# Two early loads issued by the scalar engine instead of the sync engine

## The chip, the cores and the metric

The kernel runs on all 8 cores of one Trainium2 chip; each core works on its own 4 of the 32 batches and the cores exchange nothing. The metric is the device time of the slowest core. Engines are named as in the profile: PE (matrix engine, with its weight loads as PEld), DVE (vector), ACT (scalar), POOL (GpSimd) and SP (sync, which here only issues DMAs; its queue is SPq).

## The reference

A two-layer block on `x` (32 x 128 x 256) with a context `ctx` of the same shape, cut to what matters:

```python
x = x + tanh(g_xattn[0]) * retention(layernorm(x), ctx, ctx, Wq, Wk, Wv)      # stage a
x = x + tanh(g_ffn[0])   * moe_8_experts_top2(layernorm(x), Wg, bg, We, be)   # stage b
x = x + tanh(g_xattn[1]) * attention_16_heads(ctx, layernorm(x), ctx, ...)    # stage c
x = x + tanh(g_ffn[1])   * moe_attention(layernorm(x), ...)                   # stage d, e
```

Stage a is the only one that the change touches directly. Its retention is

```python
q = xpos(layernorm(x) @ Wq, scale)       # rotated by position: cos and sin tables
k = xpos(ctx @ Wk, 1 / scale)
v = ctx @ Wv
out = ((q @ k.T) * decay_mask) @ v
```

## The kernel before

All inputs of a core lie in one DRAM tensor `data` and go, column range by column range, into one SBUF tensor `held` of 128 partitions. `LOADS` (line 39) names 18 such ranges; each is one DMA. Those of the first microseconds are

- `x0`: the first batch's x, the identity for transposes (386 columns of 4 bytes, 193 KB)
- `ctx0`: the first batch's transposed context and the key weights `wk0` (768 columns, 384 KB)
- `x1`: the second batch's x and context, the decay mask (640 columns, 320 KB)
- `turn`: the rotation tables of the keys (`turn_k`) and many small weights and biases, the gates among them (346 columns, 173 KB)
- `x2`: the third batch's x and context (512 columns, 256 KB)
- `q`: the query weights `wq0` and the rotation tables of the queries `turn_q` (768 columns, 384 KB)
- `x3` (256 KB) and `v` (the value weights, 256 KB), and after them ten more, the largest of 3072 KB

The order of everything is written out by hand: `SCHEDULE` (line 65) has one list of steps for each engine, such as `a_k.2` (stage a, keys, batch 2), and `run` plays a list in order. Each engine is in order, so a step that waits holds back all steps behind it on that engine. Steps of different engines meet through semaphores; `landed(engine, name)` (line 294) waits until the load that holds `name` has landed completely.

The steps around the change: PE first runs six `idle` steps (24 matmuls on a zero tile), then `a_k.0 a_tr.0 a_k.1 a_k.2 a_tr.1 a_q.0 a_q.1 a_k.3 a_r.0 a_v.0`. `a_k` projects the context to keys (it waits for `ctx0`, `x1`, `x2`, `x3` for batches 0 to 3), `a_tr` transposes the normalised x, `a_q` projects it to queries (`a_q.0` waits for `q`), `a_r` multiplies queries and keys. DVE runs `a_st` (statistics, waits for the batch's x), `a_nm` (normalise), `a_k` (rotates the keys, its first waits for `turn`) and `a_q` (rotates the queries, its first waits for `q`) in the order `... a_st.1 a_ag.1 a_k.0 a_st.2 a_nm.1 a_ag.2 a_k.1 a_st.3 a_q.0 ...`. ACT copies transposed tiles and values out of PSUM; its first such copy is `a_tr.0`, and the first of its steps that reads `turn` is `gates.0`.

Of the kernel before, what the change touches and what calls it, by code (L numbers as in the profile page):

```python
# [38 lines left out]
LOADS = {  # L39
    "ctx0": [("ctxt0", KT * P), ("wk0", KT * D)],  # L40
    "x0": [("x0", D), ("ident", P), ("eps", 2)],
    "v": [("wv0", KT * D)],
    "turn": [("turn_k", 2 * P), ("g", 4), ("bgate", E0), ("bq1", KT), ("bk1", 2 * KT), ("bx", E1 * BX), ("bh", 1), ("wl", E0), ("bl",
        E0), ("wgate", KT * E0), ("scales", 3), ("pick", GH)],
    "q": [("wq0", KT * D), ("turn_q", 2 * P)],
    "x1": [("x1", D), ("ctxt1", KT * P), ("decay", P)],
    "k1": [("wk1", KT * D)],
# [26 lines left out]
        e_s.3 e_mt.2 e_ua.2 e_ub.2 e_ua.3 e_mt.3 d_v.3 e_ub.3 e_v.2 e_o.0 e_o.1 e_v.3 e_o.2 e_b.3 e_o.3  # L74
    """,
    "act": """
        a_tr.0 a_tr.1 a_v.0 we_hi0.0 a_v.1 a_tr.2 gates.0 we_hi1.0 a_tr.3 a_v.2 a_v.3 b_tr.0 b_tr.1 b_hi.0 we_hi2.0 c_k.0 b_e.0
        b_e.1 b_hi.1 we_hi3.0 b_w.0 b_w.1 c_k.1 b_tr.2 b_tr.3 b_hi.2 b_e.2 b_e.3 b_w.2 c_tr.0 b_hi.3 c_k.2 c_q.0 b_w.3 c_tr.1 c_q.1
        c_mt.0 c_p0.0 c_p1.0 c_p2.0 c_p3.0 c_mt.1 c_tr.2 c_q.2 c_p0.1 c_p1.1 c_p2.1 c_p3.1 c_tr.3 c_k.3 c_q.3 c_mt.2 d_tr.0 c_p0.2
        c_p1.2 c_p2.2 c_p3.2 d_e.0 c_mt.3 c_p0.3 d_tr.1 c_p1.3 c_p2.3 c_p3.3 d_q.0 d_e.1 d_k.0 d_tr.2 d_k.1 d_q.1 d_v.0 d_v.1 d_e.2  # L80
# [26 lines left out]
        d_nm.3 d_xb.1 e_z2.0 e_z2.2 d_xb.2 d_xb.3  # L107
    """,
    "sp": """
        in_x0.0 in_ctx0.0 in_x1.0 in_turn.0 in_x2.0 in_q.0 in_x3.0 in_v.0 in_we0.0 in_we1.0 in_q1.0 in_we2.0 in_k1.0 in_vp.0  # L110
        in_we3.0 in_rows.0 in_mix.0 in_c1.0 e_out.0 e_out.1 e_out.2 e_out.3
    """,
}
# [19 lines left out]
def steps(engine):  # L133
    return [(name, int(batch)) for name, batch in (entry.rsplit(".", 1) for entry in SCHEDULE[engine].split())]
# [46 lines left out]
def build(nc, data_in, out):  # L181
    with ExitStack() as stack:
        def sb(name, *shape, dt=F32):
            return stack.enter_context(nc.sbuf_tensor(name, [P, *shape], dt))

        def ring(name, *shape, dt=F32, n=TWO):
            return [sb(f"{name}_{k}", *shape, dt=dt) for k in range(n)]

        held = sb("held", sum(n for _, n in PLACES))
        c = {}  # L190
        at = 0
# [25 lines left out]
        a_v, a_ret = ring("a_v", D, n=NB), ring("a_ret", P)  # L217
# [17 lines left out]
        b_lg, b_left, b_e = ring("b_lg", LG), ring("b_left", LG), ring("b_e", LG)  # L235
# [32 lines left out]
        sem = Semaphores()  # L268
# [25 lines left out]
        def landed(eng, *names):  # L294

            for load in dict.fromkeys(LOAD_OF[name] for name in names):
                eng.wait_ge(sem[f"loaded_{load}"], 16)

        def chosen_by(engine, t, n):

            _, values = nc.values_load_multi_w_load_instructions(  # L301
                d_ix[t % TWO][0:1, 0:n], engines=[engine], min_val=0, max_val=E1 - 1,
                skip_runtime_bounds_check_because="the padding of the logits is below any of them")
            return values

        def expert(index, j):

            return c["wx"][:, bass.ds(index * (3 * KT * D) + j * KT * D, KT * D)]

        def run(eng, engine, step_fn):  # L310
            for s, t in steps(engine):
                step_fn(s, t)

        @block.sync
        def _(sp):
            def load(name):
                at = sum(n for before in list(LOADS)[:list(LOADS).index(name)] for _, n in LOADS[before])
                end = at + sum(n for _, n in LOADS[name])
                sp.dma_start(held[:, at:end], data_in[:, at:end]).then_inc(sem[f"loaded_{name}"], 16)  # L319

            def step(s, t):
                if s == "e_out":
                    sp.wait_ge(sem["e_o.free"], t + 1)
                    sp.dma_start(out[t], e_out[t % TWO][:, :]).then_inc(sem[f"stored_{t % TWO}"], 16)
                else:
                    load(s[3:])

            run(sp, "sp", step)
            for k in range(TWO):
                sp.wait_ge(sem[f"stored_{k}"], 16 * NB // TWO)  # L330

        @block.gpsimd
        def _(pool):
# [5 lines left out]
            def step(s, t):  # L339
# [84 lines left out]
                if s in ("d_c0", "d_c1", "d_c2"):  # L424
# [6 lines left out]
                    plus(d_wx[:, j], d_part[:, :], expert(chosen[t], j)).then_inc(sem[f"{s}_done"], 1)  # L431

            run(pool, "pool", step)

        def d_parts(s, t):
# [5 lines left out]
        def _(act):  # L441
# [25 lines left out]
            def keys(step, s, t, bk, scale):  # L467

                dst = km[s][t % len(km[s])]
                act.wait_ge(sem[f"{step}.full"], t + 1)  # L470
                after(act, f"{s}_u.full", t + 1 - len(km[s]))
                for m in range(KT):
                    for odd in range(2):
                        last = nc.scalar.activation(dst[:, m, odd], psum(step, t)[:, m * P:(m + 1) * P], ACT.Identity,  # L474
                                                    bias=bk[:, odd, m:m + 1], scale=scale[:, odd:odd + 1])
                last.then_inc(sem[f"{step}.free"], 1)

            def queries(step, s, t, bq, scale):
                act.wait_ge(sem[f"{step}.full"], t + 1)
                after(act, f"{s}_u.full", t + 1 - TWO)  # L480
                for m in range(KT):
                    last = nc.scalar.activation(qt[s][t % TWO][:, m], psum(step, t)[:, m * P:(m + 1) * P], ACT.Identity,
                                                bias=bq[:, m:m + 1], scale=scale)
                last.then_inc(sem[f"{step}.free"], 1)

            def step(s, t):
                now = t % TWO
                if s == "gates":
                    landed(act, "g")
                    nc.scalar.activation(tg[:, :], c["g"], ACT.Tanh).then_inc(sem["setup_g"], 1)  # L490
# [81 lines left out]
                if s in ("d_p0", "d_p1", "d_p2"):  # L572
# [7 lines left out]
                    if earlier:  # L580
                        before, at = earlier[-1]
# [8 lines left out]
                if s == "d_v":  # L590
                    if t == 0:
# [5 lines left out]
                                         scale=d_r[now][:, 0:1]).then_inc(sem["d_v.free"], 1)  # L597

            run(act, "act", step)

        @block.vector
# [673 lines left out]
```

## Time and profile before

| what | value |
|---|---|
| time, median of 3 runs | 127.07 us (127.01 to 127.57) |
| the profiled execution's own time | 128.5 us |
| its span (core 1, the slowest) | 126.7 us |
| spans of all cores | 125.5 to 126.7 us |
| PE busy | 116.5 us, 92% |
| DVE busy | 99.4 us, 78% |
| ACT busy | 56.1 us, 44% |
| POOL busy | 38.7 us, 31% |
| moved by the DMA queue of the loads and stores | 10.67 MB |

Times inside the kernel are microseconds from the start of the span of the core named. A load "lands" when its semaphore is complete; that is seen in a profile as the start of the first instruction that waited for it. The profiled execution's time holds 1.8 us that lie outside the span of its slowest core.

### The profile page before, as it was taken

The numbers are of one execution on the slowest core, as the hardware profiler recorded it, in microseconds if no ns is written. First come the engines' busy times: TensorE is split into PE (matmuls) and PEld (weight loads), VectorE is DVE, ScalarE is ACT, GpSimd is POOL, SyncE is SP. The second block draws the span as 40 slices with busy tenths as digits, with TensorE's granted clock in tenths as the row PEclk, the third lists the DMA queues.
The fourth block names the chain that finished last, engine by engine and source line by source line (L and its number), as shares of the span: only waits on it lengthen the run. The fifth ranks groups of instructions, "written<-read, shape, count | busy, mean of one in ns | idle before, by whom it ended". The sixth has DMA issues, their size and how long they took to land.

```text
span 126.7 us, 3590 instructions; the slowest of 8 cores (125.5 to 126.7 us)
## 1 busy us (share of the span) xinstructions
PE 116.5 (92%) x1264; PEld 97.2 (77%) x1264; DVE 99.4 (78%) x321; ACT 56.1 (44%) x152; POOL 38.7 (31%) x77
## 2 busy tenths in 40 slices
PE   6977999999999989999999998899996999979891
PEld 6866998998888768776878877687785988667660
DVE  0345999579989996989895999798897979994671
ACT  4011092375520136110717646364575688539800
POOL 0226789500192016000718601706080001000240
PEclk9999988888999999999999999999999999999999
DMA  3999999999810000000000000000000000000022
GB/s 82 202 278 294 302 321 319 359 349 357 287 59 5 0 3 5 0 0 0 5 5 0 0 5 0 5 3 0 0 5 0 0 5 10 0 0 5 0 83 83
DMA packets 3185, 10.89 MB, mean 86 GB/s; under 512 B 352, under 2 KB 1120, under 8 KB 2912
## 3 DMA queue, kind: packets, MB, share of 16 engines
q1 hardware_dynamic: 3168, 10.67, 27.1%
q8 instruction: 10, 0.16, 0.5%
q14 instruction: 7, 0.06, 0.2%
HBM read 10.14 MB, written 0.52 MB: 84 GB/s over the span
## 4 chain that ended last, share of the span: by engine, by line
PE 65%; DVE 14%; issue 8%; DMA 7%; SPq 2%; DVEq 1%; POOL 1%; ACT 0%
PE bank L950 40%; PE bank L983 7%; DMA held<-data 7%; PE bank L993 6%; PE bank L1010 6%; DVE held L760 3%; PE bank L955 3%; PE bank L1000 2%; SPq L319 2%; PE bank L1123 1%; DVE held L606 1%; DVE b_wt L738 1%; DVE e_ty L788 1%; DVEq L301 1%; DVE e_smx L767 1%
## 5 line engine op out<-in xcount | busy, mean ns | idle before, releaser
L452 ACT ACTIVATE held<-bank 128x512 f32<-128x512 f32 x32 | 16.7, 607 | 11.0 <-PE bank L1000 10.8
L760 DVE SCALAR_TENSOR_TENSOR held<-bank,b_wt,held 128x256 f32<-128x256 f32 x32 | 15.3, 480 | 1.5 <-PE bank L950 0.2
L950 PE MATMUL bank<-held 128*128 128x128 f32 (+1 forms) x80 | 13.5, 315 | 1.5 <-DMA held<-data 1.5
L950 PEld LDWEIGHTS bank<-held 128*128 128x128 f32 x80 | 11.5, 204 | 2.2 <-DMA held<-data 1.8
L950 PE MATMUL bank<-we_h,b_th 128*128 128x512 f32 x32 | 11.6, 445 | 0.0
L950 PE MATMUL bank<-we_h,b_tl 128*128 128x512 f32 x32 | 10.2, 398 | 0.0
L767 DVE TENSOR_REDUCE c_smx<-bank 128x4 f32<-128x512 f32 x16 | 10.1, 680 | 0.1
L950 PE MATMUL bank<-we_l,b_th 128*128 128x512 f32 x32 | 10.1, 397 | 0.0
L767 DVE TENSOR_REDUCE e_smx<-bank 128x4 f32<-128x512 f32 x16 | 10.0, 679 | 0.1
L942 DVE SCALAR_TENSOR_TENSOR d_wx<-held,d_e 128x512 f32 x12 | 8.7, 741 | 1.8 <-issue 0.9
L950 PE MATMUL bank<-d_t,d_wx 128*128 128x128 f32 x64 | 8.9, 284 | 0.0
L417 POOL TENSOR_TENSOR e_zy<-e_ty,e_rz 128x128 f32<-128x128 f32 x4 | 1.5, 402 | 22.9 <-DVE e_rz L794 22.9
L950 PEld LDWEIGHTS bank<-d_t,d_wx 128*128 128x128 f32 x64 | 7.7, 192 | 0.4 <-issue 0.3
L370 POOL TENSOR_TENSOR c_rstd<-c_mv,held 128x1 f32<-128x1 f32 x4 | 0.8, 206 | 22.2 <-DVE c_mv L654 22.2
L950 PEld LDWEIGHTS bank<-we_h,b_tl 128*128 128x128 f32 x32 | 6.1, 192 | 1.4
L950 PEld LDWEIGHTS bank<-we_l,b_th 128*128 128x128 f32 x32 | 6.1, 190 | 1.5
L474 ACT ACTIVATE e_km<-bank,d_bx,d_sc 128x128 f32<-128x128 f32 x16 | 6.0, 456 | 2.0 <-PE bank L950 2.0
L647 DVE BATCH_NORM_STATS2 a_stats<-held 128x6 f32<-128x256 f32 x4 | 1.7, 427 | 6.2 <-DMA held<-data 6.2
L474 ACT ACTIVATE c_km<-bank,held 128x128 f32<-128x128 f32 x16 | 6.0, 468 | 0.5 <-PE bank L950 0.5
L950 PEld LDWEIGHTS bank<-we_h,b_th 128*128 128x128 f32 x32 | 5.4, 196 | 1.0 <-issue 0.4
L993 PE MATMUL bank<-e_qt,e_km 32*128 32x128 f32 x128 | 4.7, 282 | 1.6 <-ACT e_mxt L445 0.7
L950 PE MATMUL bank<-nothing 128*128 128x128 f32 x24 | 5.1, 408 | 1.0 <-DVE nothing L621 1.0
(168 smaller groups left out, 273.6 us busy)
## 6 DMA issues: line engine op xcount, KB each, us to landing
held<-data SPq DMA_DIRECT2D x1, 3072.0 KB, 26.2
held<-data SPq DMA_DIRECT2D x4, 512.0 KB, 11.7
held<-data SPq DMA_DIRECT2D x5, 256.0 KB, 9.1
held<-data SPq DMA_DIRECT2D x3, 384.0 KB, 8.7
held<-data SPq DMA_DIRECT2D x1, 1024.0 KB, 16.0
held<-data SPq DMA_DIRECT2D x1, 640.0 KB, 27.1
out<-e_out SPq DMA_DIRECT2D x4, 128.0 KB, 1.7
held<-data SPq DMA_DIRECT2D x1, 320.0 KB, 6.0
```

The source lines that it names most:

```text
L319: sp.dma_start(held[:, at:end], data_in[:, at:end]).then_inc(sem[f"loaded_{name}"], 16)
L452: nc.scalar.activation(pt[s][g][:, :, :], tiles(psum(f"{s}_u{g}", t)), ACT.Exp).then_inc(sem[f"{s}_u.free"], 1)
L474: last = nc.scalar.activation(dst[:, m, odd], psum(step, t)[:, m * P:(m + 1) * P], ACT.Identity, bias=bk[:, odd, m:m + 1], scale=scale[:, ...
L760: nc.vector.scalar_tensor_tensor(stream[t], psum(s[:4], t)[:, i * D:(i + 1) * D], b_wt[now][:, e:e + 1], stream[t], ALU.mult, ALU.add).the ...
L767: nc.vector.tensor_reduce(mx[k][now][:, GH * g:GH * (g + 1)], tiles(psum(f"{k}_s{g}", t)), axis=AX.X, op=ALU.max, negate=True).then_inc(se ...
L942: nc.vector.scalar_tensor_tensor(d_wx[:, j], expert(chosen[t][1], j), d_e[now][:, 0:1], expert(chosen[t][0], j), ALU.mult, ALU.add).then_i ...
L950: return nc.tensor.matmul(dst, lhs, rhs, start=k == 0, stop=k == last)
L955: ins = nc.tensor.transpose(dst[:, m], part, ident)
L983: ins = nc.tensor.matmul(psum(f"{s}_s{g}", t)[:, m * D:(m + 1) * D], qt[s][t % TWO][rows(g), m], keys[rows(g), m].rearrange("p o k -> p (o ...
L993: nc.tensor.matmul(psum(f"{s}_u{g}", t)[:, j * P:(j + 1) * P], keys[rows(g), j // 2, j % 2], qt[s][t % TWO][rows(g), j // 2], start=j == 0 ...
L1000: ins = nc.tensor.matmul(psum(f"{s}_u{g}", t)[:, j * P:(j + 1) * P], sel[rows(g), j], mxt[s][rows(g), :], start=False, stop=j == GH - 1, t ...
L1010: ins = nc.tensor.matmul(psum(product, t)[rows(g), n * P:(n + 1) * P], values[:, h], pt[s][g][:, j], start=True, stop=True, tile_position= ...
```

## The change

The steps `in_turn.0` and `in_q.0`, which issue the loads `turn` and `q`, leave SP's list and stand first in ACT's. `load` becomes a function that takes the engine. Nothing else changes: the same ranges, sizes, semaphores and waiting steps.

```diff
     "act": """
-        a_tr.0 a_tr.1 a_v.0 we_hi0.0 a_v.1 a_tr.2 gates.0 we_hi1.0 a_tr.3 a_v.2 a_v.3 b_tr.0 b_tr.1 b_hi.0 we_hi2.0 c_k.0 b_e.0
+        in_turn.0 in_q.0 a_tr.0 a_tr.1 a_v.0 we_hi0.0 a_v.1 a_tr.2 gates.0 we_hi1.0 a_tr.3 a_v.2 a_v.3 b_tr.0 b_tr.1 b_hi.0 we_hi2.0 c_k.0 b_e.0
...
     "sp": """
-        in_x0.0 in_ctx0.0 in_x1.0 in_turn.0 in_x2.0 in_q.0 in_x3.0 in_v.0 in_we0.0 in_we1.0 in_q1.0 in_we2.0 in_k1.0 in_vp.0
+        in_x0.0 in_ctx0.0 in_x1.0 in_x2.0 in_x3.0 in_v.0 in_we0.0 in_we1.0 in_q1.0 in_we2.0 in_k1.0 in_vp.0
...
+        def load(eng, name):
+            at = sum(n for before in list(LOADS)[:list(LOADS).index(name)] for _, n in LOADS[before])
+            end = at + sum(n for _, n in LOADS[name])
+            eng.dma_start(held[:, at:end], data_in[:, at:end]).then_inc(sem[f"loaded_{name}"], 16)
+
...
-            def load(name):
-                at = sum(n for before in list(LOADS)[:list(LOADS).index(name)] for _, n in LOADS[before])
-                end = at + sum(n for _, n in LOADS[name])
-                sp.dma_start(held[:, at:end], data_in[:, at:end]).then_inc(sem[f"loaded_{name}"], 16)
-
...
-                    load(s[3:])
+                    load(sp, s[3:])
...
             def step(s, t):
                 now = t % TWO
+                if s[:3] == "in_":
+                    load(act, s[3:])
                 if s == "gates":
```

SP's first instructions before, where 128x346 is `turn`, the 128x768 behind the 128x512 is `q`, and the first 128x768 is `ctx0`:

```order
L319 DMA held<-data 128x386
L319 DMA held<-data 128x768
L319 DMA held<-data 128x640
L319 DMA held<-data 128x346
L319 DMA held<-data 128x512
L319 DMA held<-data 128x768
L319 DMA held<-data 128x512 x2
L319 DMA held<-data 128x1024 x2
```

SP's first instructions after the change (the line of the helper is now 313):

```order
L313 DMA held<-data 128x386
L313 DMA held<-data 128x768
L313 DMA held<-data 128x640
L313 DMA held<-data 128x512 x3
L313 DMA held<-data 128x1024 x2
```

`x2`, `x3`, `v` and all behind them move up by one or two places; `x0`, `ctx0` and `x1` keep theirs.

ACT's first instructions before:

```order
L440 UNCONDITIONAL_BRANCH
L445 ACT_TABLE_LOAD
L445 ACTIVATE a_t<-bank 128x256 x2
L445 ACTIVATE a_v<-bank 128x256
L445 ACTIVATE we_h<-held 128x1024
```

and after the change:

```order
L440 UNCONDITIONAL_BRANCH
L313 DMA held<-data 128x346
L313 DMA held<-data 128x768
L445 ACT_TABLE_LOAD
L445 ACTIVATE a_t<-bank 128x256 x2
L445 ACTIVATE a_v<-bank 128x256
L445 ACTIVATE we_h<-held 128x1024
```

The two DMAs stand ahead of ACT's table load and of its first copy.

## Rows read from the trace of the kernel before

**Rows 1.** The page, part 2: DMA share in tenths, 40 slices of 3.17 us.

```profile
DMA  3999999999810000000000000000000000000022
```

**Rows 2.** Chain that ended last, core 1, first 14 us: start, us, what.

```profile
0.73 0.38 SPq L319
...
2.57 0.43 SPq L319
...
3.04 8.68 DMA held<-data
```

**Rows 3.** Timeline of PE, core 1: start, us, instruction, idle before and releaser.

```profile
1.04 5.14 PE L950 MATMUL bank<-nothing 128*128 128x128 f32 x24 [1.04 <-DVE nothing L621]
6.57 1.13 PE L950 MATMUL bank<-held 128*128 128x128 f32 x8 [0.38 <-DMA held<-data]
...
9.90 1.16 PE L950 MATMUL bank<-held 128*128 128x128 f32 x8 [1.10 <-DMA held<-data]
10.90 0.38 PE L955 MATMUL bank<-held,a_xn 128*128 128x128 f32 x2
11.77 2.05 PE L950 MATMUL bank<-a_t,held 128*128 128x128 f32 x16 [0.48 <-DMA held<-data]
...
14.55 0.61 PE L950 MATMUL bank<-a_qt,a_kt 128*128 128x128 f32 x4
```

**Rows 4.** DMA issues: destination, queue, count, KB each, median us from issue to landing.

```profile
held<-data SPq DMA_DIRECT2D x5, 256.0 KB, 9.1
held<-data SPq DMA_DIRECT2D x3, 384.0 KB, 8.7
...
held<-data SPq DMA_DIRECT2D x1, 320.0 KB, 6.0
held<-data SPq DMA_DIRECT2D x1, 193.0 KB, 2.7
held<-data SPq DMA_DIRECT2D x1, 173.0 KB, 6.5
```

**Rows 5.** Stretches, core 1: length, PE busy (instructions), granted clock, DMA share, GB/s.

```profile
0.00:8.02 8.02, 6.60 (x37) 1.00 0.74 169
0.00:9.38 9.38, 7.38 (x42) 1.00 0.78 186
24.00:27.00 3.00, 3.00 (x25) 0.81 1.11 384
```

**Rows 6.** DMA share and GB/s, core 1, first 14 us in slices of 0.35 us.

```profile
DMA  0000066986999128979799889899999898998997
GB/s 0 0 0 0 0 62 168 357 145 202 290 265 86 7 97 293 267 285 285 238 302 324 225 285 342 243 281 290 260 281 293 304 360 269 293 298 269 304 304 293
```

**Rows 7.** Timeline of ACT and DVE, core 1.

```profile
0.72 1.28 ACT L445 ACT_TABLE_LOAD   x1 [0.72 <-PEq L1269]
...
7.95 0.38 ACT L445 ACTIVATE a_t<-bank 128x256 f32<-128x256 f32 x1 [5.95 <-PE bank L955]
...
9.89 0.43 DVE L647 BATCH_NORM_STATS2 a_stats<-held 128x6 f32<-128x256 f32 x1 [0.54 <-DMA held<-data]
...
12.42 0.43 DVE L647 BATCH_NORM_STATS2 a_stats<-held 128x6 f32<-128x256 f32 x1 [1.07 <-DMA held<-data]
```

**Rows 8.** Cores: us from first to last instruction, mean granted clock.

```profile
core 0: 125.5 us, clock 0.977
core 1: 126.7 us, clock 0.978
...
core 3: 126.6 us, clock 0.974
```

**Rows 9.** Timeline of PE: first a_r.0 of core 0, then of core 3.

```profile
13.21 0.68 PE L950 MATMUL bank<-a_qt,a_kt 128*128 128x128 f32 x4 [0.22 <-DVE a_qt L676]
...
14.30 0.61 PE L950 MATMUL bank<-a_qt,a_kt 128*128 128x128 f32 x4
```

## The prediction

> **What bounds the kernel now.** I read the page's DMA row first. The DMA engines are busy from the second slice to the eleventh, at nine tenths or more in most, and nearly idle afterwards [rows 1]: the loads take the first third of the kernel, the rest is compute. Then the chain of waits. Its beginning is six issues by SP, 0.73 to 3.04 us, and one long piece that is a load in flight, from 3.04 to 11.72 [rows 2]. The sixth load of SP is `q`, so the wait that ends last in the start of this kernel is the query weights'. PE's timeline says the same from the other side: after its 24 matmuls on zeros PE waits three times for a load, 0.38 us before `a_k.0`, 1.10 before `a_k.2` and 0.48 before `a_q.0` at 11.77 [rows 3]. After that only DVE waits for a load once more, 1.07 us for `x3` until 12.42 [rows 7], and the chain is PE and DVE work to the end. So the question is only when `a_q.0` can start and `a_r.0` behind it.
>
> That a shift there reaches the end can be read from the cores against each other, since their loads land at different times. On the die of core 1, `a_r.0` starts at 13.21 on core 0, 14.30 on core 3 and 14.55 on core 1 [rows 3, 9], and their spans are 125.5, 126.6 and 126.7 us [rows 8]. 1.34 us later at `a_r.0` is 1.2 us longer in the span: a factor of 0.9.
>
> **What the load engines do then.** How far is `q` held up by being issued sixth? SP issues one load each 0.47 us; `q` is issued at 3.04 and lands 8.68 us later [rows 2], while a load of half its size issued first landed after 2.7 us [rows 4]. The long flight is the queue in front of it. Add the sizes [rows 4]: `x0` 193, `ctx0` 384, `x1` 320, `turn` 173, `x2` 256 make 1326 KB, or 1.36 MB, and with `q` 1710 KB, 1.75 MB. The bytes moved reach these marks at 8.02 us (169 GB/s by 8.02 is 1.36 MB) and 9.38 us (186 by 9.38 is 1.74 MB) [rows 5]. `x2` is seen at 9.89 [rows 7], `q` at 11.72, so a load is seen 1.9 to 2.3 us after the byte count passes its end. From 5.25 us on the engines are busy 0.7 to 0.9 and more in every slice at 225 to 360 GB/s, mostly near 285 [rows 6]. The loads are limited by moving bytes, not by issuing them.
>
> **The change part by part.**
>
> *`turn` and `q` issued earlier.* ACT starts its first instruction at 0.72 [rows 7]. With SP's price of an issue, 0.38 to 0.43 us, `turn` is issued at about 0.7 instead of 2.10 and `q` at about 1.2 instead of 3.04. Both now come ahead of, or beside, `ctx0`, `x1` and `x2`.
>
> *`x2` later in bytes.* This is the term that decides. `a_q.0` stands on PE behind `a_k.0`, `a_tr.0`, `a_k.1`, `a_k.2` and `a_tr.1`, so it needs `x2` as much as it needs `q`, and `x2` before it. On SP's own queue `x0`, `ctx0`, `x1` and `x2` are 1153 KB. The two loads on the other queue are 557 KB and are asked for from the start, so they are through before `x2` is, whether the engines take rows in turn from both queues or in the order of issue. Then `x2` completes at 1710 KB, the place that `q` had: by the byte count 9.38 us, plus a lag between the 1.9 of `x2` and the 2.3 of `q`; I take 2.0, so 11.4 us. Before, it was 9.89. From `x2` to a possible start of `a_q.0` PE needs `a_k.2` and `a_tr.1`: 9.90 to 11.28 (10.90 + 0.38), which is 1.38 us [rows 3]. So `a_q.0` starts at 11.4 + 1.4 = 12.8 instead of 11.77: 1.0 us later. The wait for `q` goes, and the work that lay in front of it, and was free, comes behind the last load.
>
> *`ctx0` and `x1` later.* If rows are taken in turn, `ctx0` (577 KB on its queue) completes with 557 KB of the other behind it, some 2 us later at 285 GB/s: 8.6 for 6.57. `a_k.0`, `a_tr.0` and `a_k.1` are then done at about 11, before `x2` is seen. They cost nothing as long as 11.4 holds.
>
> *SP's list shorter by two.* `x3` and all behind are issued 0.9 us earlier, but their place in the byte count is the same. `x3` is seen at 12.42 [rows 7], also after the change. DVE's `a_st.3` waits for it, ahead of the queries' rotation, which comes after `a_q.0` at about 13.8 now: hidden.
>
> *ACT's two issues.* They put the table load, 1.28 us from 0.72 [rows 7], off to about 1.6. ACT's first copy is at 7.95, after 5.95 us of idleness, and will not be earlier. Nothing; if the cover were gone it would be 0.9 us.
>
> Bounds for the disputed term. Above: lag of 2.3 on `x2`, `a_q.0` at 13.1, 1.3 us later. Below: the second queue makes the whole stream faster, since the engines stand nearly idle in two slices at 4.5 to 5.3 us (7 and 97 GB/s) and are slow in the first ones [rows 6]. At 290 GB/s from the first byte (1.75 us) 1.75 MB are through at 7.8 and not at 9.38: 1.6 us earlier. At the 384 GB/s that the largest rows reach at 24 to 27 us [rows 5] it would be 6.3, about 3 us earlier. I take the value without a gain, because the share of the engines is already 0.9 in most slices and nothing shows that the hole comes from the queue.
>
> The sum: +1.0 us at `a_q.0` times 0.9 is +0.9 us, on the profiled execution 128.5 to 129.4, on the median of the runs 127.07 to 128.0 us.
>
> By the Trainium skill (DMA: Bandwidth & Descriptors, "Issuing engines are not separate DMA queues") loads from several engines run on the same 16 DMA engines and interleave, and a second issuer saves only sequencer time. Two issues of 0.43 us would be 0.9 us of it; by that rule the gain is at most this, and the trace gives SP's issue time no weight, as loads land 6 to 9 us after it. The same page ("Queues, rings and completion order") has each engine take packets in turn from the queues that have work; by this `ctx0` is late as above, which no run here shows yet.
>
> **The rivals.**
>
> *A. The second queue fills the hole (faster).* Place: the DMA engines between 1.75 and 5.3 us. It decides if `x2` is seen before 10.4 us, that is over 1.0 us earlier than forecast. For it: the hole in [rows 6] comes while loads issued long before wait, which looks like a limit of the one queue. Against: the engines are busy just ahead of it. With the whole 1.6 us, `x2` is at 9.8, `a_q.0` at 11.2, 0.6 earlier, time 126.5. With overlap that lifts the rate too, another 0.6: 125.9 would be an extreme.
>
> *B. About half of that (no change).* The hole of some 0.7 us is filled and the first slices a little: `x2` at 10.4 to 10.6, `a_q.0` at 11.8 to 12.0, time 127.1 to 127.3. The same time results if the engines serve SP's queue first, so that `q` lands as before, and the change does nothing that matters.
>
> *C. PE slows down after the longer wait.* The 24 matmuls on zeros took 5.14 us, 0.21 us each; the eight behind them 1.13, 0.14 each [rows 3]. PE would now idle 2.4 us before `a_k.0` instead of 0.38. If it came back at the slower pace, `a_k.2`, `a_tr.1`, `a_q` and more, some 26 matmuls at 0.07, add 1.8: 129.6. Against: waits of 1.10 left the pace as it was.
>
> **How the numbers follow.** A measurement of this kernel can tell about 0.5%, 0.64 us, from no change. The forecast, 128.0, has 0.53, with its own range 127.7 to 128.8. Rival A has 0.17, rival B 0.26, rival C 0.04. Slower is the forecast and C: 0.57. Same is B: 0.26. Faster is A: 0.17. The range takes in B and most of A: 126.4 to 129.0.
>
> **What would show it.** In the profile after: `a_k.2` starts at about 11.4 and not 9.90, released by a load; `a_q.0` at about 12.8 with no wait for a load before it; `a_k.0` after 8 us. The chain should start with SP's fourth issue. DMA rates after 5.3 us stay near 285 GB/s. I am wrong if `a_k.2` starts before 10.4, if the hole at 4.5 to 5.3 us is gone and the bytes moved by 9.38 us are well above 1.75 MB, or if `a_r.0` comes later and the span does not follow.

## The result: 2.5% slower, with the clock of PE falling behind a longer wait

The changed kernel takes 130.49 us (median of 6 runs, 130.11 to 130.84), the kernel before 127.36 in the same rounds. The ratio is 1.025, with a 95% interval of 1.0223 to 1.0277: slower by 3.1 us. The forecast was 128.0 with a range up to 129.0. The direction was right, the size was not. Some executions of these kernels have a die at a lower clock and are several per cent longer; they are left out of every comparison of times.

The spans of the changed kernel's cores (us, mean granted clock), which answer to [rows 8]:

```profile
core 3: 126.7 us, clock 1.000
core 4: 129.0 us, clock 0.969
core 5: 128.9 us, clock 0.969
```

Core 4 is the slowest now. Its part of [rows 2], the chain from the start (start, us, what), is:

```profile
0.73 0.38 SPq L313
1.11 0.05 issue
1.16 7.70 DMA held<-data
8.86 0.14 issue
9.00 2.04 PE bank L952 x8
11.04 0.43 PE bank L957 x2
11.47 3.41 PE bank L952 x16
```

The load in flight at the head of the chain is SP's second, issued at 1.16: `ctx0`. It is not `q` any more, and not `x2`, which the forecast had put there. From 9.00 to `a_r.0` PE waits for no other load. The chain begins with `ctx0` on cores 4 to 7 and with SP's third load, `x1`, on cores 0 to 3; it begins with `x2` on none. PE's timeline on core 4 (start, us, instruction, idle before and releaser), to be held against [rows 3]:

```profile
1.04 4.75 PE L952 MATMUL bank<-nothing 128*128 128x128 f32 x24 [1.04 <-DVE nothing L623]
9.00 2.04 PE L952 MATMUL bank<-held 128*128 128x128 f32 x8 [3.20 <-DMA held<-data]
10.84 0.63 PE L957 MATMUL bank<-held,a_xn 128*128 128x128 f32 x2
11.26 3.62 PE L952 MATMUL bank<-held 128*128 128x128 f32 x16
14.67 0.60 PE L957 MATMUL bank<-held,a_xn 128*128 128x128 f32 x2
15.10 1.96 PE L952 MATMUL bank<-a_t,held 128*128 128x128 f32 x16
...
17.79 0.61 PE L952 MATMUL bank<-a_qt,a_kt 128*128 128x128 f32 x4
```

Two things are to be seen. The wait before `a_k.0` is 3.20 us, where it was 0.38. And the eight matmuls of `a_k.0` take 2.04 us, where they took 1.13; the sixteen of `a_k.1` and `a_k.2` take 3.62. The stretches of core 4 (length, PE busy and instructions, granted clock, DMA share, GB/s) say why:

```profile
0.00:8.00 8.00, 4.75 (x24) 1.00 0.75 177
8.00:9.00 1.00, 0.00 (x1) 0.64 0.92 225
9.00:15.00 6.00, 6.00 (x28) 0.50 0.98 303
15.00:17.00 2.00, 2.00 (x19) 0.97 1.09 327
```

Within the long wait the granted clock goes from 1.00 to 0.50, the 1.2 GHz level, and stays there for six busy microseconds. `a_r.0` starts at 17.79, 3.24 us later than the 14.55 of [rows 3].

Core 3 of the same execution kept its clock at 1.00 although it too waited for `ctx0` until 8.85. It shows the same late load without the fall of the clock:

```profile
8.85 1.13 PE L952 MATMUL bank<-held 128*128 128x128 f32 x8 [2.32 <-DMA held<-data]
9.82 0.38 PE L957 MATMUL bank<-held,a_xn 128*128 128x128 f32 x2
10.04 2.33 PE L952 MATMUL bank<-held 128*128 128x128 f32 x16
12.21 0.42 PE L957 MATMUL bank<-held,a_xn 128*128 128x128 f32 x2
12.47 1.95 PE L952 MATMUL bank<-a_t,held 128*128 128x128 f32 x16
...
15.15 0.61 PE L952 MATMUL bank<-a_qt,a_kt 128*128 128x128 f32 x4
```

From `a_k.0` to `a_r.0` it needs 6.3 us, core 4 needs 8.8. On the other six cores, whose clocks fell too, `a_r.0` is at 15.9 to 17.9.

The stream of bytes did not get faster. By 9.38 us core 4 had moved the same 186 GB/s on average that [rows 5] shows for core 1 before; over all cores it is 179 to 192 now and 186 to 196 before.

```profile
0.00:9.38 9.38, 5.14 (x26) 0.94 0.77 186
```

### The profile page after: what moved, and what is told of

It is laid out like the page before. It is cut to its first block, busy times and chain, and to the rows that moved or that the text cites. A ratio compares the mean times of both kernels' runs of the same rounds, so it can differ in the third digit from the quotient of the medians.

```text
span 129.0 us, 3590 instructions; the slowest of 8 cores (126.7 to 129.0 us)
## 1 busy us (share of the span) xinstructions
PE 116.9 (91%) x1264; PEld 97.4 (76%) x1264; DVE 99.3 (77%) x321; ACT 56.4 (44%) x152; POOL 38.9 (30%) x77
## 4 chain that ended last, share of the span: by engine, by line
PE 61%; DVE 19%; issue 8%; DMA 6%; POOL 2%; DVEq 1%; SPq 0%; ACT 0%
PE bank L952 36%; PE bank L985 7%; PE bank L995 6%; DMA held<-data 6%; PE bank L1012 6%; DVE held L762 3%; PE bank L957 3%; PE bank L1002 2%; DVE we_l L639 2%; DVE held L608 1%; POOL b_rstd L370 1%; PE bank L1125 1%; POOL b_rstd L374 1%; DVE c_yt L818 1%; DVE e_ty L790 1%
## 5 line engine op out<-in xcount | busy, mean ns | idle before, releaser
L452 ACT ACTIVATE held<-bank 128x512 f32<-128x512 f32 x32 | 16.7, 607 | 11.1 <-PE bank L1002 10.8
L952 PE MATMUL bank<-held 128*128 128x128 f32 (+1 forms) x80 | 14.8, 342 | 3.2 <-DMA held<-data 3.2
L952 PEld LDWEIGHTS bank<-held 128*128 128x128 f32 x80 | 13.1, 234 | 3.7 <-DMA held<-data 3.4
L952 PE MATMUL bank<-we_h,b_th 128*128 128x512 f32 x32 | 11.5, 439 | 0.1
L445 ACT ACTIVATE a_t<-bank 128x256 f32<-128x256 f32 x4 | 1.5, 381 | 12.0 <-PE bank L957 12.0
## 6 DMA issues: line engine op xcount, KB each, us to landing
held<-data SPq DMA_DIRECT2D x1, 1024.0 KB, 15.2
out<-e_out SPq DMA_DIRECT2D x4, 128.0 KB, 1.9
```

Of the source, the lines that this page charges most:

```text
L452: nc.scalar.activation(pt[s][g][:, :, :], tiles(psum(f"{s}_u{g}", t)), ACT.Exp).then_inc(sem[f"{s}_u.free"], 1)
L952: return nc.tensor.matmul(dst, lhs, rhs, start=k == 0, stop=k == last)
```

## The experiments

These theories are put against each other. **B:** what a load costs is decided by the bytes ahead of it, whichever engine asks. How the two queues are served is then a second question: **O**, in the order in which the loads are asked for, or **T**, in turn from both. **Q:** issuing from ACT, or a second queue, costs something in itself. **W:** the longer wait of PE lets its granted clock fall, and that is a cost of its own; its rival **L** takes the low clock for a side effect that waits hide. All diffs are against the changed kernel if no other is named.

### How long is the kernel before, in a second profile

No edit. 

> The kernel before, unchanged, for a second profile. The first one shows a granted clock of 0.81 from 17 to 33 us on die 0, which the profiles of the changed kernel don't have. If that stretch belongs to the profiled execution alone, this profile has spans of 125 to 125.9 and a time near 127.2; if it belongs to the kernel, it is there again.

Measured 127.4 us, ratio 1.0014 (0.9998 to 1.0029). The spans are 124.6 to 125.6, slowest core 5, whose PE timeline is

```profile
6.33 1.23 PE L950 MATMUL bank<-held 128*128 128x128 f32 x8
...
9.50 1.16 PE L950 MATMUL bank<-held 128*128 128x128 f32 x8 [0.83 <-DMA held<-data]
10.50 0.38 PE L955 MATMUL bank<-held,a_xn 128*128 128x128 f32 x2
11.69 2.05 PE L950 MATMUL bank<-a_t,held 128*128 128x128 f32 x16 [0.81 <-DMA held<-data]
13.58 1.06 PE L950 MATMUL bank<-held 128*128 128x128 f32 x8
14.47 0.61 PE L950 MATMUL bank<-a_qt,a_kt 128*128 128x128 f32 x4
```

and whose clock from 17 to 33 us is 1.00:

```profile
17.00:33.00 16.00, 15.65 (x104) 1.00 1.01 337
```

So the 0.81 stretch [rows 5] belonged to that one execution, whose time was 128.5, and made it some 1.1 us longer (its spans are `a_r.0` plus 112.1 to 112.3 on that die). With it gone a simple relation shows: on all eight cores of this profile the span is the start of `a_r.0` plus 111.1 to 111.3 us. It holds on seven of the eight cores of the changed kernel too (111.0 to 111.2); on core 3, which kept its clock, it is 111.5. So a shift of PE at `a_r.0` reaches the end in full.

### Is the fall of the clock there again

No edit to the changed kernel. 

> The changed kernel once more, for a second profile. Theory W: the granted clock is at 0.50 for 3 to 6 us after 8.5 us on most cores again, a_r.0 on the slowest core at 17 to 18.5, the span a_r.0 plus 111.1, time 130.1 to 130.9. If the fall is a matter of one execution, it shows on few cores here and the time of this execution is near 129.

The two executions that can be compared took 130.39 and 130.61 us (ratio 1.0235, 1.017 to 1.030). Seven of eight cores have a mean clock of 0.969 to 0.987, one kept 1.00. `a_r.0` starts at 17.53 on the slowest core and at 15.07 on the one that kept its clock. It is the kernel's doing, not one execution's.

### The clock kept up: more matmuls on zeros

```diff
-IDLE = 2
+IDLE = 3
```

on the changed kernel. 

> The changed kernel with 36 matmuls on zeros, which end at about 7.2 us, before ctx0 lands, so they delay nothing, and PE's wait for ctx0 is 0.8 to 1.9 us. This is to size the late loads alone. Theory W: the clock stays at 1.00 on nearly all cores, a_r.0 at 15.0 to 15.5 on all, time 128.6 to 129.2, 1.3 to 1.9 above before; what is left to 130.5 is the clock. If the clock falls all the same, the time is 130 or more.

Measured 129.23 us, ratio 1.0159 (1.0133 to 1.0184). The clock is at 0.997 or more on every core of the profile. The slowest core, 7:

```profile
core 7: 127.3 us, clock 1.000
```

It now works at the quick pace behind a wait that is still 1.74 us:

```profile
1.04 6.43 PE L952 MATMUL bank<-nothing 128*128 128x128 f32 x36 [1.04 <-DVE nothing L623]
9.22 1.13 PE L952 MATMUL bank<-held 128*128 128x128 f32 x8 [1.74 <-DMA held<-data]
...
15.55 0.61 PE L952 MATMUL bank<-a_qt,a_kt 128*128 128x128 f32 x4
...
18.82 0.41 PE L957 MATMUL bank<-held,a_xn 128*128 128x128 f32 x2 [0.20 <-POOL a_xn L381]
```

This splits the loss: 1.6% or 2.0 us (129.23 against 127.18) are the late loads, the other 0.9% or 1.2 us of the 2.5% are the clock. Theory W holds, L falls. The load part has two pieces. `a_r.0` is at 15.55 for 14.47, 1.1 us. The span is that plus 111.6 to 111.9 here, some 0.5 to 0.7 more than 111.1: the last row shows PE waiting for POOL's normalised x of batch 3, whose statistics stand on DVE behind the late key rotations (`a_st.3` starts at 13.63 for 12.33). What is late there is `x1`. DVE's `a_st.1` stands ahead of the first key rotation and waits for `x1`, on this core and on core 5 of the second profile of the kernel before:

```profile
10.42 0.43 DVE L649 BATCH_NORM_STATS2 a_stats<-held 128x6 f32<-128x256 f32 x1 [4.13 <-DMA held<-data]
```

```profile
7.35 0.43 DVE L647 BATCH_NORM_STATS2 a_stats<-held 128x6 f32<-128x256 f32 x1 [1.68 <-DMA held<-data]
```

On seven of the eight cores of this profile, and on core 3 of the changed kernel, which kept its clock, the chain that ended last begins with `x1` and goes on over DVE and POOL. Nor is it `x2` that sets `a_q.0` on core 7: PE has work without a gap from `ctx0` at 9.22 to `a_q.0` at 12.87.

> The changed kernel with 48 instead of 24 matmuls on zeros ahead of a_k.0. Theory W (the longer wait of PE for ctx0 lets its granted clock fall to one half, and the slow stretch costs time on top of the late loads): the wait for ctx0 shrinks to under 1 us, the granted clock stays 1.00 up to 15 us on all cores, a_r.0 starts at about 15.2 to 15.6 as on core 3 of the changed kernel (15.15, which kept its clock), and the time falls from 130.5 to about 128.5 to 129. Theory L (only the late loads cost, the clock is a side effect hidden behind waits): the time stays at 130 to 130.5.

With `IDLE = 4` on the changed kernel it is 129.13 us (1.0101 to 1.0154 times before), all clocks at 0.996 or more, `a_r.0` at 14.8 to 15.7. The zero matmuls now end at 8.1 to 9.6 us and on most cores it is they, not `ctx0`, that set `a_k.0`. The result is the same within the intervals.

### The same zero matmuls without late loads

`IDLE = 4` on the kernel before. 

> The kernel before with 48 instead of 24 matmuls on zeros, so a_k.0 starts at about 9 instead of 6.6 although the loads are as before. It holds PE back as the changed kernel does, at full clock. Theory W: a_k.0 at about 9.0, no wait for a load until a_r.0, which then starts at about 15.0 to 15.4, and the time is within 0.5 us of the changed kernel with 48 zero matmuls, about 128 to 128.5. If the second queue costs something of its own (theory Q), this kernel is more than 1 us faster than that one.

Only one of its eight executions can be compared, 128.33 us, so there is no ratio, and the profile is read on the six cores with a mean clock of 0.996 or more: `a_k.0` starts at 8.7 to 9.5, PE waits for no load before `a_r.0`, and the spans are 125.9 to 126.8, against 126.4 to 127.5 for the changed kernel with the same matmuls. It gives no sign of a large cost of the second queue, but it is too weak to settle anything. One thing it does show: the span is `a_r.0` plus 111.4 to 111.7 here too, although `x1` is on time. A late `a_k.0` holds up the key rotations as a late `x1` does.

> The kernel before with 12 instead of 24 matmuls on zeros, loads untouched. PE then idles from about 3.7 us to ctx0 at 6.5, some 2.8 us, with no load later than before. Theory W (an idle PE alone brings the clock down): the granted clock is 0.50 for some microseconds after a_k.0 on most cores, and the time is 1 to 3 us above before, 128.3 to 130.3. Theory L (clock a side effect that waits hide): within 0.3 us of before, 127.3.

With `IDLE = 1`, 12 matmuls, the ratio is 1.0091 (1.0058 to 1.0124), some 1.2 us slower, with loads as before. On core 1 (timeline of PE):

```profile
1.04 2.93 PE L950 MATMUL bank<-nothing 128*128 128x128 f32 x12 [1.04 <-DVE nothing L621]
6.71 2.05 PE L950 MATMUL bank<-held 128*128 128x128 f32 x8 [2.74 <-DMA held<-data]
```

The slow pace is there, but on this core, the slowest, not the cause that I had written: its granted clock is 1.00 in these stretches. The zero matmuls had run at 0.24 us each up to their end, so PE had not yet come to the quick pace. On cores 5 to 7 the granted clock did fall, to 0.50 from about 8 to 11.5 us; on the others it did not, where theory W had it fall on most. So the trace shows a slow PE in two ways, as a granted clock of 0.50 and as a pace of 0.25 us a matmul under a granted clock of 1.00. The 1.2 us are what a slow PE costs here with every load on time.

### Order or queue

On the kernel before, all loads on SP, close to the order in which the changed kernel asks for them:

```diff
-        in_x0.0 in_ctx0.0 in_x1.0 in_turn.0 in_x2.0 in_q.0 in_x3.0
+        in_x0.0 in_turn.0 in_ctx0.0 in_q.0 in_x1.0 in_x2.0 in_x3.0
```

> All loads on SP as before, but in the order x0, turn, ctx0, q, x1, x2, x3: the same bytes ahead of x1 and x2 as in the changed kernel, with no second queue. ctx0 has 750 KB up to its end instead of 577 (changed kernel with rows taken in turn: 1134). Theory B (what counts is the bytes ahead of a load): ctx0 is seen at about 7.2 to 7.6, so PE idles only some 1.3 us and keeps its clock, x1 at about 9.8 to 10, x2 at about 11.2, a_q.0 at about 12.6; time about 128. Theory Q (the queue itself costs): within 0.3 us of the kernel before, 127.3.

Measured 131.85 us, ratio 1.0331 (1.030 to 1.0362): even slower than the changed kernel, with no second queue at all. Theory Q falls. `ctx0` is seen at 6.5 to 8.7, then `x1` at 10.0 to 11.4, after waits of up to 2.1 us. The clock falls on six cores, on two during the wait for `ctx0` (2.3 and 2.9 us), on one just behind it, on three during the wait for `x1`, and it stays low up to 17.5 us on one. My 128 had `ctx0` at 7.2 to 7.6 and `x1` by 10.0, and the clock kept. Against the changed kernel `x1` comes up to 0.9 us later, and on three cores the clock stays low for 7 us; how much each of these adds is not shown.

### One load at a time

Only `turn` on ACT, `q` fifth on SP. 

> Only turn (173 KB) is issued by ACT; q is SP's fifth load. Theory B: ctx0 has 173 KB more ahead of it, 0.6 us, seen at about 7.0 to 7.2; x1 and x2 and q complete at the same byte counts as before or a little before (x1 at 1070 KB instead of 897), so a_q.0 and the time are those of the kernel before within 0.3 us, 127.3; the granted clock does not fall. Theory Q: slower by a good part of the 3 us, above 128.

Measured 127.42, ratio 1.0004 (0.9987 to 1.002), no fall of the clock: `turn` is harmless, and so is an issue from ACT in itself, which speaks against Q once more. 173 KB ahead of `ctx0` bring it to 6.5 to 7.4, and `a_q.0` starts at 10.8 to 11.6 as before.

Only `q` on ACT, `turn` fourth on SP. 

> Only q (384 KB) is issued by ACT, turn stays SP's fourth load. Theory B (bytes ahead of a load, rows taken in turn from the two queues): ctx0 has 384 KB more ahead of it, seen at 7.7 to 8.1 instead of 6.5; x1 and x2 complete at 1281 and 1710 KB, x2 at about 11.2 to 11.5, a_q.0 at about 12.7. The granted clock falls on some cores, as waits of 1.5 us and more before a_k.0 and another before a_k.2 come together. Time 128.5 to 130.5. If only the two loads together do harm (ctx0 over 8 us), it is below 128.

Ratio 1.0196 (1.0151 to 1.0241), the times 129.29 to 130.71. `ctx0` is seen at 7.1 to 8.9 and the clock falls on five cores, down to a mean of 0.969. The harm is `q`: 384 KB that PE needs after `ctx0`, `x1` and `x2`, ahead of the 384 KB that it needs first. Something unforeseen is with it: on four cores `x0` too comes late, 6.6 to 6.9 instead of 3.3 to 4.

### In which order are two queues served

ACT waits for `x0` before it issues `turn` and `q`:

```diff
                 if s[:3] == "in_":
+                    landed(act, "x0")
                     load(act, s[3:])
```

> As the changed kernel, but ACT waits until x0 has landed (about 3.5 us) before it issues turn and q. Theory B: ctx0 is through before they start, so a_k.0 is back at about 6.6; x1 comes at about 9 and x2, which still has all 1710 KB ahead, at 11.3 to 11.6, a_q.0 at 12.7. If the granted clock stays at 1.00 the time is 128 to 128.5, which is what the forecast on record gives for late loads alone; if it falls after the two waits, 129 to 131. Theory Q (issuing by ACT or the second queue costs in itself): as the changed kernel, 130.5.

In every execution of this kernel some cores have a mean clock of about 0.82, so there is no time to compare (the six took 144.3 to 146.2 us). The other cores have spans of 130.5 to 133.6 us, against 124.3 to 125.9 of the kernel before in the same rounds; every theory missed that. On core 1 (timeline):

```profile
3.45 1.28 ACTq L313 DMA_DIRECT2D held<-data  x2
...
12.22 0.76 DVE L617 TENSOR_TENSOR a_ktab<-bank,held 128x256 f32<-128x256 f32 x2 [4.01 <-DMA held<-data]
```

```profile
15.32 3.78 PE L953 MATMUL bank<-a_t,held 128*128 128x128 f32 x16 [0.92 <-DMA held<-data]
```

`turn`, 173 KB, asked for at 3.45, is seen at 12.22. DVE stands for 4 us in front of the first key rotation, with the statistics and the normalisation of later batches behind it, and PE behind those. `q` is later still: `a_q.0` waits for it on every core, until 15.0 to 17.0, and its sixteen matmuls take 3.78 us where they took 2.05. `a_r.0` comes at 19.6 to 22.3. Which queue was served when is what matters here:

```profile
0.00:11.60 11.60, 8.15 (x50) 1.00 0.83 210
```

When ACT asked, SP had asked for six or seven loads, `x0` to `v` or `we0`, 1665 to 2177 KB. With `turn` this is 1.88 to 2.41 MB. 2.44 MB had moved by 11.6 us, and 2.04 MB by 10.2, which is the lag of 2 us ahead of 12.22. So `turn` was served behind at least six loads asked for earlier, although its own queue was empty. By an estimate from the same rows, taken in turn it would have been through when twice its own bytes, 0.35 MB, had moved behind the 0.33 MB of the first 3.45 us (96 GB/s), long before 2.04 MB.

ACT's issues put where SP's had been, behind its table load and a 128x1 copy:

```diff
-        in_turn.0 in_q.0 a_tr.0 a_tr.1
+        probe.0 in_turn.0 in_q.0 a_tr.0 a_tr.1
```

> ACT issues turn and q, but only after its table load and one 128x1 copy, so at about 2.3 and 2.8 us, close to SP's 2.10 and 3.04 in the kernel before. Theory O (loads of both queues are served in the order in which they are asked for, so only the moment of issue counts): turn comes behind ctx0, x1 and x2, q behind x2 or x3, all are seen within some 0.5 us of before, the granted clock stays at 1.00, time 127 to 127.6. Theory T (the engines take rows in turn from the two queues): q and turn overtake x1 and x2, as little stands in ACT's queue; x2 is seen after 10.8 and the time is 128 or more. Theory Q (a second queue costs in itself): over 128 too, with x2 on time.

ACT issued at 2.25 and about 2.7. `turn` is seen at 9.2 to 10.0, about where `x2` was seen before, and `q` at 11.8 to 12.4, about where `x3` was: each one place further back, as the order of asking `x0 ctx0 x1 x2 turn x3 q` has it. Theory O is confirmed in its order, theory T falls, since nothing was overtaken. But my time was wrong: 130.08 us, ratio 1.0218 (1.0194 to 1.0243). One place is about 1 us. PE waits for DVE's normalised x and then for `q`, and on four cores the clock falls between 12 and 13 us, `a_r.0` at 16.4 to 16.7 there against 14.6 to 15.2 on the others, which had much the same waits. The start of this kernel has no slack for these two loads one place later.

`x0` and `turn` on ACT, SP beginning with `ctx0`. 

> Two queues again, but ACT issues x0 and turn, and SP ctx0, x1, x2, q, x3. No load that PE waits for has more bytes ahead of it than before, and ctx0 is asked for 0.4 us earlier. Theory B: ctx0 seen at 6 to 6.5, x2 and q as before or up to 0.3 us earlier, clock at 1.00, time 126.9 to 127.4, the same as before. Theory Q: slower, over 128.

`x0` alone on ACT. 

> ACT issues x0 alone; SP starts with ctx0, then x1, turn, x2, q, x3. All SP loads are asked for 0.46 us earlier than before. Theory O: ctx0 is seen at 5.6 to 6.3, x2 and q 0.1 to 0.3 us earlier, x0 up to 0.5 us later, which costs only if a_tr.0 waits for it as in the run with x0 and turn on ACT. If x0 is on time the spans are 124.5 to 125.5 and the time is 126.3 to 127; if it is late on some cores again, 127.5 to 128.5.

Ratios 1.0095 (1.0057 to 1.0132) and 1.0112 (1.0087 to 1.0137): both slower, with an unchanged clock on nearly all cores; the 126.9 to 127.4 expected of the first was missed, and the second, 128.79 us, lies just above its 127.5 to 128.5 for a late `x0`. On four cores each time `x0` is seen at 6.9 to 7.2, with `ctx0`; on the others at 4.6 to 5.5. Two cores of the run with `x0` alone, first 3, then 2 (timeline of DVE's first statistics):

```profile
7.08 0.43 DVE L649 BATCH_NORM_STATS2 a_stats<-held 128x6 f32<-128x256 f32 x1 [6.09 <-DMA held<-data]
```

```profile
4.87 0.43 DVE L649 BATCH_NORM_STATS2 a_stats<-held 128x6 f32<-128x256 f32 x1 [3.89 <-DMA held<-data]
```

Here two loads asked for in the same moment from two queues share the engines, and the small one may land only with the large one. The cores that were spared have the shortest spans of all in the run with `x0` alone, 123.9 to 124.6.

That called for the same order with a gap: SP issues `x0` at 0.73, ACT `ctx0` at 1.02, SP the rest.

```diff
                 if s[:3] == "in_":
+                    act.wait_ge(sem["warm_ready"], 1)
                     load(act, s[3:])
```

> ACT issues ctx0 alone, after DVE's first memset, at about 1.0 us; SP issues x0 at 0.73, then x1, turn, x2, q, x3 from 1.16 on. The order of asking is that of the kernel before, x0, ctx0, x1, turn, x2, q, but all behind x0 are asked for 0.15 to 0.46 us earlier. Theory O (served in order of asking, two loads asked for within 0.1 us share the engines): x0 stays at 3.3 to 4 us, as ctx0 is asked for 0.25 us behind it, ctx0 and the others come as before or 0.1 to 0.3 us earlier, time 126.9 to 127.4. If a second queue shares the engines whenever it has work, x0 is seen at 4.5 to 7 us on some cores as in the run with x0 alone on ACT, and x1 at its side comes early at the cost of ctx0: 127.8 or more.

Measured 127.49, ratio 1.0001 (0.9977 to 1.0025). `x0` is back at 3.2 to 3.9 on all cores, spans 124.1 to 125.7. Asking 0.2 to 0.5 us earlier for everything behind it gains nothing that can be measured; no version here beats the kernel before.

## Why the prediction was wrong, point by point

- *The loads are limited by moving bytes.* Right: 186 GB/s by 9.38 us on the slowest core before and after. A faster stream, as rivals A and B had it, did not occur. By the Trainium skill (DMA: Bandwidth & Descriptors, "Issuing engines are not separate DMA queues") DMAs started on several engines at once save only the time that it takes to start them. The trace agrees, 179 to 192 GB/s over the cores against 186 to 196 before.
- *`ctx0` and `x1` later cost nothing as long as 11.4 holds.* This is the step that failed, and in two ways. `ctx0` came at 8.0 to 9.15, as worked out, but a wait is not only time. PE's granted clock fell to 0.50 on seven cores, and the work that should have been hidden in front of `x2` took twice as long and became the chain: 1.2 us net. I had it as rival C and gave it 0.04, since waits of 1.10 us had left the pace alone. That row said nothing on a wait more than twice as long; the chance was mis-sized, and with it the range. C's 1.8 us were worked out from a pace of 0.21 us a matmul, where 0.25 was measured. The second way is `x1`: DVE's `a_st.1` waits for it until 10.0 to 10.5, and the key rotations and the statistics of batches 2 and 3 stand behind it. The forecast followed `x1` only on PE, and called `a_st.3` hidden; with the clock kept up it came at 13.63 for 12.33 and did not wait for its own load.
- *A load is late by the bytes ahead of it; `x2` decides, seen at 11.4, and `a_q.0` starts at 12.8.* The bytes were about right: `x2` had landed by 11.2 on core 3. The path was not: no chain of the changed kernel begins with `x2`. With the clock kept up `a_q.0` starts at 12.9 on the slowest core, but behind `ctx0` and `x1` and the work that follows them. That this figure came out is in part luck.
- *Factor 0.9 from `a_r.0` to the end.* It is 1.0 where PE's own work is the chain (spans at 111.1 us behind `a_r.0`). The 0.9 was 1.2 over 1.34, read from cores of one execution with a low clock from 17 to 33 us and spans given to 0.1 us.
- *The sum, +0.9 us.* The loads late at full clock cost 2.0 us. 1.1 of it is at `a_r.0`, where 1.0 was forecast; some 0.6 comes in behind `a_r.0`, by DVE and POOL, and was not in the sum. The rest, 0.3, need be no third cost: the two profiled executions that are compared, 129.1 and 127.47 us, are 1.6 apart, where the medians are 2.0 apart.
- *Rows taken in turn, or order of issue.* The forecast left this open and was the same for both. The Trainium skill (DMA: Bandwidth & Descriptors, "Queues, rings and completion order") has each engine take packets in turn from the queues with work. Here a load on an empty second queue waited behind 1.7 to 2.2 MB asked for earlier on the other. The measurement decides for this kernel: served in order of asking, and shared only between loads asked for in the same moment.
- *ACT's two issues and the late table load.* Nothing, as said: the table load starts at 1.64 us, and ACT's first copy still waits for PE, at 10.23 on core 3.

What stays open is which waits bring the clock down. In the changed kernel it fell on core 0 after 1.47 us and another 0.64 us of waiting, and did not on core 3 after 2.32.

## What to carry to other kernels

When the loads of a kernel's start are bound by bytes, as here, treat the order in which they are asked for as one schedule across all issuing engines; moving a load to an idle queue moves it forward in that order, and what is needed sooner moves back. Follow every waiting engine behind a load that moves back: here PE waited for `ctx0` and DVE for `x1`. A wait of PE can have a second price beside its length, the pace of the matmuls behind it, so work "hidden in front of the next load" should be priced at the slow pace too. Before a shift is scaled from one core to another, look whether their clocks differ later on.

## What the runs showed of the hardware that I had not expected

- A 173 KB load on an otherwise empty queue took 8.8 us to be seen (3.45 to 12.22), behind six or seven loads for which the other queue had been asked first.
- Two loads asked for at 0.72 and 0.73 us: the 193 KB one was seen at 4.6 to 5.5 us on some cores and at 6.9 to 7.2 with the 384 KB one on others. With 0.3 us between the requests it was 3.2 to 3.9 on all.
- The granted clock, 1.00 through waits of 1.10 us, fell to 0.50 on seven of eight cores behind waits for `ctx0` of 1.47 to 3.37 us, and stayed there for 3 to 6.5 us of full work.
- After 12 matmuls on zeros and a wait of 2.74 us the matmuls ran at half pace with the granted clock at 1.00.
